# Another order of units in the last batch of a fused attention and FP4 FFN layer

**Trace summary.** The page is one execution under the profiler, slowest core; times in us unless marked ns, Lnnn a source line. Parts: engine busy times, 40 slices in busy tenths (PEclk is TensorE's granted clock), DMA queues, the critical chain, the costliest instruction groups (busy, mean ns, idle before and its releaser), DMA issues.

```text
span 721.0 us, 15146 instructions
## 1 busy us (share of the span) xinstructions
PE 551.1 (76%) x5863; PEld 254.8 (35%) x5863; DVE 520.4 (72%) x887; ACT 408.2 (57%) x598; POOL 372.7 (52%) x505
## 2 busy tenths in 40 slices
PE   4265998588898887898889788977988879772633
PEld 3132343233243333444334334343434343331513
DVE  0379888488788966788788767778898774268682
ACT  2310777377585765566577655855768658552320
POOL 4530023010648865665777947376698574633352
PEclk9755999799999999999999989999999999895555
DMA  3295005702210084020130381021200000000000
GB/s 106 59 237 144 2 3 131 178 2 54 55 44 17 2 201 109 1 54 16 40 89 2 73 203 35 2 54 32 67 17 2 3 1 2 17 15 0 0 15 15
DMA packets 34220, 37.88 MB, mean 53 GB/s; under 512 B 6390, under 2 KB 19766, under 8 KB 34150
## 3 DMA queue, kind: packets, MB, share of 16 engines
q1 hardware_dynamic: 33238, 36.39, 20.6%
q10 hardware_dynamic: 912, 0.54, 0.3%
HBM read 19.64 MB, written 16.78 MB: 51 GB/s over the span
## 4 chain that ended last, share of the span: by engine, by line
PE 32%; DVE 26%; POOL 21%; issue 12%; ACT 6%; DMA 2%; SPq 1%; POOLq 0%; DVEq 0%; ACTq 0%
DVE top L865 15%; PE yt_ps L580 8%; PE ring L544 4%; PE ring L561 4%; PE misc L519 3%; POOL hc L1225 3%; POOL hx L1233 2%; POOL hx L1231 2%; ACT probs L740 2%; PE misc L490 2%; POOL hx L1235 2%; PE misc L475 2%; PE ring L531 1%; PE misc L504 1%; POOL eg L1289 1%
## 5 line engine op out<-in xcount | busy, mean ns | idle before, releaser
L865 DVE TENSOR_REDUCE top<-ring 128x2 f32<-128x1024 f32 (+3 forms) x384 | 350.5, 949 | 87.1 <-PE ring L531 52.8
L740 ACT ACTIVATE probs<-ring 128x1024 f32<-128x1024 f32 x288 | 292.1, 1025 | 110.2 <-PE ring L531 73.7
L580 PE MATMUL yt_ps<-probs,v_op 128*32 128x512 f32 (+3 forms) x1536 | 165.6, 521 | 0.6 <-ACT probs L740 0.6
L561 PE MATMUL ring<-q_op,k_op 59*128 59x512 bf16 (+3 forms) x768 | 121.2, 339 | 44.4 <-DVE top L865 31.0
L544 PE MATMUL ring<-k_op,q_op 56*128 56x512 f16 (+3 forms) x768 | 126.8, 353 | 33.1 <-DMA k_op<-scratch_k 17.2
L544 PEld LDWEIGHTS ring<-k_op,q_op 56*128 56x128 bf16 x768 | 38.0, 95 | 148.8 <-issue 92.3
L1284 POOL TENSOR_TENSOR r<-r,yq 128x128 f32<-128x128 f32 x32 | 16.1, 502 | 118.8 <-DVE yq L904 118.8
L561 PEld LDWEIGHTS ring<-q_op,k_op 59*128 59x128 f16 x768 | 37.4, 94 | 109.8 <-DVE top L865 54.3
L531 PE MATMUL ring<-ident,mask_s 64*128 64x64 bf16 x1024 | 58.8, 197 | 0.0
L531 PEld LDWEIGHTS ring<-ident,mask_s 64*128 64x128 bf16 x1024 | 47.0, 100 | 16.3 <-issue 4.4
L531 PEld LDWEIGHTS ring<-ident,mask_t 64*128 64x128 bf16 x1024 | 45.9, 98 | 17.1 <-issue 2.9
(11 more groups left out here) (187 smaller groups left out, 789.8 us busy)
## 6 DMA issues: line engine op xcount, KB each, us to landing
q_op<-scratch_q SPq DMA_DIRECT2D x32, 224.0 KB
k_op<-scratch_k SPq DMA_DIRECT2D x32, 224.0 KB
scratch_k<-k_part SPq DMA_DIRECT2D x32, 192.0 KB, 3.2
scratch_q<-q_part SPq DMA_DIRECT2D x32, 128.0 KB, 3.1
scratch_q<-q_part SPq DMA_DIRECT2D x16, 192.0 KB, 3.3
xp<-in_L_attn_x_dram SPq DMA_DIRECT2D x4, 512.0 KB, 5.3
r<-in_L_attn_x_dram SPq DMA_DIRECT2D x8, 256.0 KB, 2.8
out_dram<-z SPq DMA_DIRECT2D x8, 256.0 KB, 2.3
```

The lines of the kernel that those rows point to most:

```text
L561: last = nc.tensor.matmul(ring[slot][:, e, at:at + n], k_op[lo:lo + rows, pair, j * P:(j + 1) * P], q_op[lo:lo + rows, pair, (c + 1) * CHU ...
L580: last = nc.tensor.matmul(yt_ps[32 * q:32 * (q + 1), lo:CHUNK], v_op[:, j, 4 * a + q, :], probs[:, (STEPS * a + tile) % P_RING, q % 2, at: ...
L740: nc.scalar.activation(probs[:, n % P_RING, :, :], ring[(2 * n + 1) % 3][:, :, :], ACT.Exp, scale=SCALE).then_inc(t_exp.sem, 1)
L865: last = nc.vector.tensor_reduce(top[:, kc, :, p, i], ring[slot][:, :, at:at + n], AX.X, ALU.max)
```

**Starting point.**

| | before |
|---|---|
| time, median of 2 runs | 732.94 us (730.65 to 735.22) |
| the profiled execution's own time | 723.99 us |
| its span | 721.0 us |
| busy in the span: TensorE (PE) | 551.1 us, 76% |
| VectorE (DVE) | 520.4 us, 72% |
| ScalarE (ACT) | 408.2 us, 57% |
| GpSimd (POOL) | 372.7 us, 52% |
| mean granted TensorE clock | 0.883 of full |
| VectorE row maxima | 384 instructions, 350.5 us |
| ScalarE exponentials of the scores | 288 instructions, 292.1 us, the last begun at 636.7 us |

**Computes.**

```python
k_eff = (W_dq.T @ W_uq.T @ W_uk).reshape(nh, hs, n_kvl)
v_eff = jnp.transpose((W_uv.T @ W_o.T).reshape(n_kvl, nh, hs), (1, 0, 2))
c_kv = x @ W_dkv.T
q = (x @ W_dq.T @ W_uq.T).reshape(B, T, nh, hs)
q_lat = jnp.einsum('bqhd,hdl->bhql', q, k_eff)
attn = jnp.einsum('bhql,bkl->bhqk', q_lat, c_kv) / sqrt(hs)
attn = jax.nn.softmax(jnp.where(causal, attn, -jnp.inf), axis=-1)
y_lat = jnp.einsum('bhqk,bkl->bhql', attn, c_kv)
y = jnp.einsum('bhql,hld->bqhd', y_lat, v_eff).reshape(B, T, C)
x = _layernorm(x + y)
def fp4_quant_dequant(x):            # blocks of 16 along the last dim
    scale = jnp.maximum(jnp.max(jnp.abs(xb), axis=-1, keepdims=True) / 6.0, 1e-12)
    idx = jnp.searchsorted(_MID, jnp.abs(xb / scale))
    return (_GRID[idx] * jnp.sign(xb) * scale).reshape(shape)
def fp4_linear(x, w): return jnp.einsum('bsk,nk->bsn', fp4_quant_dequant(x), fp4_quant_dequant(w))
x = _layernorm(x + fp4_linear(silu(fp4_linear(x, w_gate)) * fp4_linear(x, w_up), w_down))
```

**Patch.** In the last batch the quads are cut into units: quad 0 whole, chunk 0 of quads 1 and 2, chunk 1 of quad 1, chunk 0 of quad 3, and chunk 1 of quads 2 and 3. A unit has its own row maxima, written into the operand by six small transfers, so three more of these per execution. Chunk 0 of all heads is then done at step 46, and the norm of chunk 0 and the FFN's first tiles of the last batch are placed at steps 52 to 80 of a count that goes through the body (below 72) and the tail (from 72). To make chunks separable, the order of the maxima tiles within a quad is changed, with the same shapes and number. The tables of all batches get new steps, the copy out comes behind the exponential of its step, and the schedule is built from absolute steps.

```diff
-    S_LIST = [[(i, kc, p, at, n) for i, kc, at, n in tile] for p in range(PAIRS) for tile in (
-        [(3, 0, 0, 4 * P)], [(0, 0, 0, P), (2, 0, P, 3 * P)], [(1, 0, 0, 2 * P), (5, 1, 2 * P, 2 * P)],
-        [(4, 0, 0, 4 * P)], [(5, 0, 0, 4 * P)], [(6, 0, 0, 4 * P)], [(7, 0, 0, 4 * P)],
-        [(4, 1, 0, P), (6, 1, P, 3 * P)], [(7, 1, 0, 4 * P)])]
+    S_LIST = [[(3, 0, p, 0, 4 * P)] for p in range(PAIRS)]
+    S_LIST += [[(0, 0, p, 0, P), (2, 0, p, P, 3 * P)] for p in range(PAIRS)]
+    S_LIST += [[(1, 0, p, 2 * P * p, 2 * P) for p in range(PAIRS)]]
+    S_LIST += [[(i, 0, p, 0, 4 * P)] for i in range(PER, NT) for p in range(PAIRS)]
+    S_LIST += [[(4, 1, p, 0, P), (6, 1, p, P, 3 * P)] for p in range(PAIRS)]
+    S_LIST += [[(5, 1, p, 2 * P * p, 2 * P) for p in range(PAIRS)]]
+    S_LIST += [[(7, 1, p, 0, 4 * P)] for p in range(PAIRS)]
...
-    W_STEP = [3, 5, 6, 6, 10, 11, 12, 14, 16, 17, 17, 18]
+    W_STEP = [4, 5, 5, 6, 10, 11, 12, 15, 16, 17, 17, 18]
...
-    YN, MT, OUT, TAIL_YN = [10, 20], 13, [6, 18], 3
+    TILES = (range(0, 5), range(5, STEPS))
+    USUAL = [(a, (0, 1)) for a in range(QUADS)]
+    FINAL = [(0, (0, 1)), (1, (0,)), (2, (0,)), (1, (1,)), (3, (0,)), (2, (1,)), (3, (1,))]
+
+    def units(b):
+
+        return FINAL if b == B - 1 else USUAL
+
+    ORDER, UNIT_END, GROUPS, WEIGH, FREED, LAST_W = {}, {}, {}, {}, {}, {}
+    for b in (0, B - 1):
+        ORDER[b] = [(u, a, t) for u, (a, chunks) in enumerate(units(b)) for c in chunks for t in TILES[c]]
+        UNIT_END[b] = [max(n for n, tile in enumerate(ORDER[b]) if tile[0] == u) for u in range(len(units(b)))]
+        GROUPS[b] = [(a, c) for a, chunks in units(b) for c in chunks]
+        place = {(a, t): n for n, (_, a, t) in enumerate(ORDER[b])}
+        WEIGH[b] = sorted((place[a, w[0]] + W_STEP[k] - w[0], GROUPS[b].index((a, w[1])), k, a)
+                          for k, w in enumerate(W_LIST) for a in range(QUADS))
+        FREED[b] = [max(m + 1 for m, (_, _, k, aa) in enumerate(WEIGH[b]) if aa == a and t in [x for x, _ in W_LIST[k][3].values()])
+                    for _, a, t in ORDER[b]]
+        LAST_W[b] = [max(m for m, w in enumerate(WEIGH[b]) if w[1] == g) for g in range(len(GROUPS[b]))]
+
+    def kind_of(b):
+
...
+    YN, MT, OUT = [4, 2], 2, [0, 0]
     FFN = {
-        "gate": [4, 9, 18, 24, 30, 36, 43, 50], "up": [6, 13, 19, 27, 34, 37, 47, 52], "clamp": [2, 10, 18, 26, 30, 36, 44, 49],
-        "ln": [5, 11, 19, 28, 30, 39, 46, 51], "sig": [6, 14, 20, 29, 33, 39, 49, 52], "h": [7, 14, 21, 30, 35, 40, 50, 50],
-        "amax": [8, 16, 24, 30, 35, 40, 51, 54], "hinv": [8, 18, 24, 32, 37, 42, 52, 54], "hdiv": [7, 18, 23, 33, 38, 42, 54, 54],
-        "hexp": [11, 20, 26, 33, 39, 42, 54, 56], "hround": [11, 20, 27, 35, 41, 43, 54, 59], "ht": [15, 25, 29, 40, 45, 48, 58, 60],
+        "gate": [4, 8, 18, 24, 30, 36, 41, 48], "up": [6, 14, 22, 27, 32, 37, 42, 50], "clamp": [4, 8, 18, 27, 31, 36, 42, 48],
+        "ln": [5, 15, 22, 28, 31, 39, 45, 49], "sig": [5, 15, 22, 28, 31, 39, 45, 49], "h": [6, 15, 22, 30, 33, 39, 49, 50],
+        "amax": [9, 17, 24, 30, 35, 40, 49, 52], "hinv": [9, 17, 24, 30, 35, 40, 49, 52], "hdiv": [9, 18, 25, 32, 36, 41, 49, 52],
+        "hexp": [11, 21, 26, 33, 39, 41, 51, 53], "hround": [11, 23, 27, 35, 41, 43, 52, 55], "ht": [16, 26, 29, 40, 45, 49, 58, 60],
     }
     NEXT = {
-        "xt": [8, 9], "k": [13, 16], "krest": [17, 20], "q": [22, 23], "v": [15, 17],
+        "xt": [9, 9], "k": [12, 15], "krest": [17, 20], "q": [20, 21], "v": [19, 25],
     }
     LAST = {
-        "x1t": [1, 26], "down": [43, 43, 61, 62],
+        "x1t": [3, 27], "down": [44, 44, 62, 62],
...
     NORM = {
-        "lnstat0": [66, 4], "lnstat1": [65, 5], "lnmean": [66, 6], "lnrstd": [66, 6], "lnnorm": [66, 7], "xamax": [68, 11], "xinv": [68, 11],
-        "xdiv": [68, 12], "xexp": [69, 15], "xround": [70, 16],
+        "lnstat0": [66, 4], "lnstat1": [65, 5], "lnmean": [66, 5], "lnrstd": [67, 5], "lnnorm": [69, 5], "xamax": [69, 10], "xinv": [69, 10],
+        "xdiv": [69, 12], "xexp": [70, 16], "xround": [70, 16],
...
     NORM2 = {
-        "zstat0": [53, 64], "zstat1": [58, 71], "zmean": [61, 71], "zrstd": [61, 71], "znorm": [62, 71],
+        "zstat0": [52, 64], "zstat1": [58, 69], "zmean": [62, 69], "zrstd": [62, 69], "znorm": [62, 71],
     }
     TAIL_FFN = {
-        "gate": [2, 5, 8, 11, 14, 17, 20, 23], "up": [3, 6, 9, 12, 15, 18, 21, 24], "clamp": [3, 6, 9, 12, 15, 18, 21, 24],
-        "ln": [3, 6, 9, 12, 15, 18, 21, 24], "sig": [3, 6, 9, 12, 15, 18, 21, 24], "h": [4, 7, 10, 13, 16, 19, 22, 25],
-        "amax": [5, 8, 11, 14, 18, 20, 23, 26], "hinv": [6, 9, 12, 15, 18, 21, 24, 27], "hdiv": [6, 9, 12, 15, 18, 21, 24, 27],
-        "hexp": [7, 10, 13, 16, 19, 22, 25, 28], "hround": [8, 11, 14, 17, 20, 23, 26, 29], "ht": [10, 13, 16, 19, 22, 25, 28, 31],
+        "gate": [63, 67, 69, 75, 80, 83, 86, 90], "up": [65, 69, 73, 77, 82, 85, 86, 94], "clamp": [64, 68, 71, 75, 80, 83, 86, 92],
+        "ln": [65, 69, 72, 77, 80, 84, 86, 93], "sig": [65, 69, 72, 77, 82, 84, 86, 93], "h": [66, 70, 73, 77, 82, 85, 89, 95],
+        "amax": [67, 70, 74, 78, 82, 87, 89, 95], "hinv": [67, 71, 74, 78, 83, 87, 89, 95], "hdiv": [68, 71, 74, 78, 83, 87, 89, 95],
+        "hexp": [69, 72, 74, 78, 84, 87, 91, 95], "hround": [69, 72, 74, 78, 85, 87, 92, 97], "ht": [71, 74, 78, 80, 87, 90, 97, 97],
     }
     TAIL_LAST = {
-        "x1t": [1, 12], "down": [20, 20, 32, 32],
+        "x1t": [61, 80], "down": [86, 86, 103, 103],
     }
     TAIL_NORM = {
-        "lnstat0": 4, "lnstat1": 4, "lnmean": 4, "lnrstd": 4, "lnnorm": 5, "xamax": 6, "xinv": 6, "xdiv": 6, "xexp": 7, "xround": 7,
+        "lnstat0": [52, 76], "lnstat1": [52, 76], "lnmean": [54, 76], "lnrstd": [54, 77], "lnnorm": [55, 77], "xamax": [55, 79], "xinv": [56, 79],
+        "xdiv": [57, 79], "xexp": [57, 79], "xround": [58, 79],
     }
     TAIL_NORM2 = {
-        "zstat0": [21, 33], "zstat1": [21, 33], "zmean": [21, 33], "zrstd": [21, 33], "znorm": [22, 34],
+        "zstat0": [86, 108], "zstat1": [86, 103], "zmean": [86, 108], "zrstd": [86, 110], "znorm": [87, 110],
     }
...
-    events = [(at, kind, -1, t) for kind, steps in FFN.items() for t, at in enumerate(steps)]
-    events += [(at, kind, 1, c) for kind, steps in NEXT.items() for c, at in enumerate(steps)]
-    events += [(at, kind, -1, c) for kind, steps in LAST.items() for c, at in enumerate(steps)]
-    events += [(at, kind, -c, c) for kind, steps in NORM.items() for c, at in enumerate(steps)]
-    events += [(at, kind, -1, c) for kind, steps in NORM2.items() for c, at in enumerate(steps)]
...
+    schedule = [[[] for _ in range(BODY)] for _ in range(B + 1)]
+
+    def stage(b, at, kind, k):
+
+        if b + at // BODY >= 0:
+            schedule[b + at // BODY][at % BODY].append((kind, b, k))
+
+    for b in range(B):
+        for g, (a, c) in enumerate(GROUPS[kind_of(b)]):
+            end = WEIGH[kind_of(b)][LAST_W[kind_of(b)][g]][0]
+            stage(b, end + OUT[c], "out", g)
+            stage(b, end + YN[c], "yn", g)
+        for u, end in enumerate(UNIT_END[kind_of(b)]):
+            stage(b, end - STEPS - LEAD + MT, "mt", u)
+        for kind, steps in NEXT.items():
+            for c, at in enumerate(steps):
+                stage(b, at - BODY, kind, c)
+        if b < B - 1:
+            for kind, steps in [*FFN.items(), *LAST.items(), *NORM2.items()]:
+                for k, at in enumerate(steps):
+                    stage(b, at + BODY, kind, k)
+            for kind, steps in NORM.items():
+                for c, at in enumerate(steps):
+                    stage(b, at + BODY * c, kind, c)
+        else:
+            for table in (TAIL_FFN, TAIL_LAST, TAIL_NORM, TAIL_NORM2):
+                for kind, steps in table.items():
+                    for k, at in enumerate(steps):
+                        stage(b, at, kind, k)
...
-        return [(kind, b + d, k) for s, kind, d, k in (events if b < B else tail) if s == n and 0 <= b + d < B]
+        return schedule[b][n]
+
+    def at_end(kind, k):
+
+        return {**TAIL_FFN, **TAIL_LAST}[kind][k] >= BODY
...
             elif (kind, b, k) == ("v", 0, 1) or (kind, b, k) == ("x1t", B - 1, 1) or (kind == "down" and b == B - 1 and k >= 2):
                 place = ("yt_ps", yt_ps[:, :])
-            elif b == B - 1 and kind in ("gate", "up", "ht"):
+            elif b == B - 1 and kind in ("gate", "up", "ht") and at_end(kind, k):
                 n = ("gate", "up", "ht").index(kind)
                 place = (f"ring{n}.{k % 2}", ring[n][:, k % 2, :])
...
 
-            def max_rows_in(b, a):
-
-                sp.wait_ge(mt_cp.sem, mt_cp.at(b, a))
+            def max_rows_in(b, u):
+
+                a, chunks = units(b)[u]
+                sp.wait_ge(mt_cp.sem, mt_cp.at(b, u))
+                if chunks == (1,):
+                    sp.wait_ge(t_mm.sem, t_mm.at(b, UNIT_END[kind_of(b)][units(b).index((a, (0,)))]))
```

(161 more changed lines are left out.)

8 lines of the change are left out of this document (removed).

**Predicted.** The prediction took the end to be bound by each FFN tile's chain of vector steps, every one waiting for another engine. It summed 18 - 5 - 1 + 3 = 15 us off 732.9, so 718 us, with 706 to 730.

**After the run.** The kernel now needs 5.2% less time.

| | before | after |
|---|---|---|
| time, median | 731.26 us (723.19 to 740.59, 10 runs) | 690.78 us (688.0 to 692.86, 11 runs) |
| ratio | | 0.9483, 95% interval 0.9447 to 0.9518 |
| span of the profiled execution | 721.0 us | 688.1 us |
| its own time | 723.99 us | 690.0 us |
| busy: PE, DVE | 551.1, 520.4 us | 535.2, 518.8 us |

The change made the kernel 5.2% faster. The other seven run from 723.19 to 731.83 us, 728.6 us in the mean, which puts the gain at about 38 us. The two profiles stand 32.9 us apart, since the profiled execution of before is one of its fastest. What follows explains these 32.9 us; why the kernel before scatters more than the new one is open.

The account below looks back on a forecast made before the run.

Parts of the forecast that it names:

- 4 us either way and 3 us to the good: All batches: new tables keep nearly every attention step and shift FFN steps by a few; 4 us either way, leaning 3 faster.
- 18 us forecast: Tail: tile 4 quantised 26 us after the last output transpose, against about 44 us before; 18 us saved.
- chunk 1's norm (11.7 us): Tail: the norm kept at the end, sized by chunk 0's norm before, 11.7 us from transpose to transpose.
- 3 us of tile 3: Tail: 3 us for interleaved work of tile 3, of which part goes beside attention.
- 11 us of tile 4: Tail: an FFN tile alone takes about 11 us, read from 22.0 us holding a first tile and a norm.
- 5 us of delay: Last attention steps: three FFN tiles with transposes add about 7 us to TensorE, of which 5 us count as delay.
- 1 us for the maxima: Last batch: three more units of row maxima cost perhaps 1 us.
- 7 us of matmuls: Last attention steps: gate and up products of three tiles, with their transposes, add about 7 us on TensorE.
- The opposing case: TensorE and ScalarE wait for tiles beside last units; shifted tables add waits, 8 us per batch; near 745 us; slower 0.07.

**Why the prediction missed the time.**

**The direction was right, the size was not.** 15 us and 718 us were forecast, with 706 to 730; it was 690.78 us. The main cause of the measured outcome is the new steps in the usual batches, which the change sets beside its subject: put alone into the kernel before, the five tables of jobs took it from 727.21 to 696.34 us, and of these the FFN table alone to 703.73 us. With the order of maxima tiles, the weighing steps and the place of the copy out, all without the new last batch, the kernel takes 685.52 us, less than the changed kernel's 690.78.

**The step that failed: "the new tables keep nearly every attention step in its place and shift FFN steps by a few", 4 us either way and 3 us to the good.** With the last batch as before and all the rest of the change kept, the kernel is 41.7 us faster in the medians (727.21 to 685.52) and 38.5 in the spans; in the changed kernel 29.2 us of this stand in the two middle bodies. The five tables are worth 30.9 us; the order of maxima tiles, the weighing steps and the place of the copy out are worth another 10.8 us, for which the forecast had no term. That the steps are shifted by a few only is true, but it does not follow that little changes. Each engine takes its instructions in order, so a job placed before its input is ready holds what stands behind it until another engine has delivered. The Trainium skill, "TensorE: Matmul & The Clock Gate", section "Architectural detail: the array is 16× 32×32, not 1× 128×128", calls the queues of ScalarE and VectorE strict FIFO; the trace before agrees: ScalarE stood 2.60 us before a copy of FFN transposes, with the next exponential behind it, in a place where three steps took 13.0 us. The room was in sight: a middle body took 155 us, with TensorE busy for 131 and VectorE for 122, so for about 24 us even the busiest engine stood still. The prediction looked for a bound only in the tail.

**The clock adds to it.** Behind such a wait the granted clock fell to 0.50 for the next matmuls. The middle bodies before have seven such stretches, about 31 us in all; those after have none. Over both of them the new kernel's TensorE is busy 13.2 us less with the same matmuls, at a clock of 1.00 against 0.96 and 0.95. That is up to 13 of the 29 us; it is read from the profiles, and no run separates it in full from the waits that come before each fall. The waits count without it, too: with the FFN table alone the middle bodies are 10.4 us shorter together, at a clock that stayed at 0.95 and with TensorE busy only 2 us less. Nor does a run say which FFN job weighs most: with the FFN table alone the pressure moved from steps 27 to 30 to steps 21 to 27, and the table for the next batch's jobs, worth nothing alone (727.9 us), belongs to a win of 7.4 us beside it.

**The tail: 18 us forecast, 17.4 measured, in part by luck.** The forecast was that three tiles and the first norm go beside attention, so that the end keeps chunk 1's norm (11.7 us), 3 us of tile 3 and 11 us of tile 4: 26 us from the last output transpose to the rounding of tile 4, against 44. It was 31.9 against 46.4, a gain of 14.5 us. The first norm did leave the tail, but of the tiles only tile 0 was rounded before the last exponential. Tiles 1 to 3 were rounded behind it, at 626.33, 631.14 and 639.50 us, with VectorE working on tiles 2 and 3 between the pieces of chunk 1's norm. So this norm took 20.2 us from transpose to transpose (623.85 to 644.02) and not 11.7 with 3 behind it; from there to tile 4 it was 11.7 us, near the 11 forecast. What made up for most of it had no term in the forecast: the last output transpose follows the last exponential sooner by 3.0 us. Against the kernel with the same tables and the old last batch, the tail is 20.1 us shorter.

**The price in the last body, the second step that failed: 5 us of delay and 1 us for the maxima were forecast; it was 23.7 us.** Against the kernel before the last body grew by only 15.8 us, because the tables shortened it by 7.9 at the same time; with the old order of units and the new tables it takes 120.3 us, and 144.0 in the changed kernel. The runs show three parts. With the new order of units alone, the jobs left at the end, the last body takes 130.4 us, 10.1 more. Of these, some 6 us stand in the first six steps, where rows of maxima stand in SyncE's queue behind a store which waits for a norm, and 4 us are spread over the rest. Moving these rows ahead in the changed kernel gave 684.58 us, 6.2 less, and brought its first six steps from 17.8 to 13.5 us, where the old order has 10.7. The other 13.6 us come with the jobs beside the units. The forecast counted 7 us of matmuls for them and 5 us of delay; TensorE is busy 6.7 us more (118.9 against 112.2 us), so the 7 us of matmuls were right, but the body grew by twice that. The largest place is the steps 60 to 63: 11.0 us, against 5.7 with the jobs left at the end and 4.9 with the old order. ScalarE waits up to 3.2 us for the transpose of chunk 0 behind its norm. Then come 24 down products of the batch before, which stand near there in every kernel; here they take 3.74 us with the clock at 0.78 in the stretch shown and VectorE idle, where they took 2.94 us in both of the others. Groups of waits after, 587 to 621 us (who for whom: total, times, longest), and the busy time of one stretch:

```profile
ACT probs L806 <- PE ring L628: 3.7, 3, 3.2
PE misc L577 <- POOL hx L1297: 3.6, 2, 3.3
ACT xq_t L784 <- PE misc L565: 3.2, 1, 3.2
```

```profile
603.00:606.00 3.00, 3.00 (x23) 3.00 (x23) 0.00 (x0) 0.55 (x1) 0.00 (x0) 0.78 0.01 3
```

So the part that gives the change its name, from which the forecast had 12 us (18 less 5 and 1), lost 5.6 us of span (688.1 against 682.5 us without it): 20.1 won in the tail, 23.7 paid in the last body, and 2.0 in earlier stages, which is about what such stages differ by anyway. With the late rows sent first it is level: 681.9 against 682.5 us.

**The opposing case** (in-order waits beside the units and in each batch, 745 us) named the right mechanism with the wrong sign for the usual batches: the waits were there before and the tables took a good part of them away. It did come true in the last body, though not by enough to make the kernel slower.

**What to carry to other kernels.**

In a schedule of steps on in-order queues, first compare each body's length with its busiest engine: the gap is room that new steps may win, even when no work is removed. Here it was 24 us of 155, 14.5 us came back, and no FFN step had moved by more than five. Work moved from a tail into a body is paid for by the waits it brings there, not only by its busy time: here 6.7 us of matmuls cost 13.6 us of body. Time both stages. When a unit of work is cut finer, look through each queue for what now stands ahead of its small transfers.

**What the runs showed of the hardware.**

- Waits cost TensorE twice: after a stretch with 1.34 busy us out of 3.10 the granted clock was 0.58 in the next 3 us and 0.50 in the 3 us behind them, and three transposes took 0.87 us where three of the same kind took 0.55 at full clock.
- Six transfers of rows of maxima took 3.67 us to issue in SyncE's queue, about 0.6 us each. Two such groups took 10.2 and 10.8 us together, since the second waits for ScalarE's copy in between. ScalarE could go on 6.8 us after the first transfer of a group was issued.
